# Second attention: the mask under the row maxima is added on TensorE by a matmul with the identity, and VectorE takes one plain maximum per head

### Which function is being tuned?

```python
def _L1_xattn_ref(q, k, v, mask, Wq, bq, Wk, bk, Wv, bv, Wo, bo):
    ...
    qh = proj(q, Wq, bq)
    kh = proj(k, Wk, bk)
    vh = proj(v, Wv, bv)
    scores = jnp.einsum('bhqd,bhkd->bhqk', qh, kh) / math.sqrt(D_K)
    scores = jnp.where(mask[:, None, :, :] == 0, -1000000000.0, scores)
    attn = jax.nn.softmax(scores, axis=-1)
    out = jnp.einsum('bhqk,bhkd->bhqd', attn, vh)
    concat = out.transpose(0, 2, 1, 3).reshape(B, -1, D_MODEL)
    return concat @ Wo.T + bo
```

### What was edited?

The scores for the maxima get the mask in PSUM: for each half of the queries an identity matmul of the bf16 mask opens the accumulation, and the scores are added to it, as `scores` does already with the mask of the transposed side. VectorE then reads both halves of the bank with a single negated maximum, where it added the mask and took the maximum in one instruction for each half. The multiplication by -1 on GpSimd, once a quarter, falls away, as does the scratch tile. The two halves belong to one head; a bank holds one head before and after.

```diff
@@ -1099,7 +1099,6 @@
-        masked_scores = sb("masked_scores", [P, 2, 2, S], BF16) if full_mask else None
@@ -1175,7 +1174,10 @@
                 else:
                     for t in range(2):
-                        i = pe.matmul(bank[:, t * S:(t + 1) * S], q_[:, t * P:(t + 1) * P], k_, start=True, stop=True)
+                        dst = bank[:, t * S:(t + 1) * S]
+                        if full_mask:
+                            pe.matmul(dst, c.identb[:, :], keys.maskq[:, t, :], start=True, stop=False)
+                        i = pe.matmul(dst, q_[:, t * P:(t + 1) * P], k_, start=not full_mask, stop=True)
                 i.then_inc(max_ready, 1)
@@ -1367,20 +1369,12 @@
-            if full_mask:
-                dve.wait_ge(keys.masks_made, 2)
             for h in range(H):
 
                 dve.wait_ge(max_ready, h + 1)
                 bank = c.psum[MAXB[h % 2]]
-                if full_mask:
-                    for t in range(2):
-                        i = dve.tensor_tensor_reduce(out=masked_scores[:, h % 2, t, :], in0=bank[:, t * S:(t + 1) * S],
-                                                     in1=keys.maskq[:, t, :], scale=1.0, scalar=NEG, op0=ALU.add,
-                                                     op1=ALU.max, accum_out=nmax[:, h // 8, t, h % 8:h % 8 + 1])
-                else:
-                    i = dve.tensor_reduce(nmax[:, h // 8, :, h % 8], bank[:, :].rearrange("p (t k) -> p t k", t=2),
-                                          AXX, ALU.max, negate=True)
+                i = dve.tensor_reduce(nmax[:, h // 8, :, h % 8], bank[:, :].rearrange("p (t k) -> p t k", t=2),
+                                      AXX, ALU.max, negate=True)
                 i.then_inc(max_read, 1)
@@ -1420,8 +1414,6 @@
                 at_least(pool, mT_ready, quarter)
-                if full_mask:
-                    chain(pool.tensor_scalar(src, src, -1.0, 1.0, ALU.mult, ALU.mult))
```

### What does the profiler show before the change?

One profiled execution on the slowest core, in us unless ns is written; L12 is line 12 of the kernel. 1 busy time (PEld: TensorE's weight loads), 2 busy tenths in 40 slices (PEclk: granted clock), 3 DMA queues, 4 the chain that ended last, 5 costly groups with the idle time before them and its releaser, 6 DMA issues. The chain is left out here.

```text
span 452.1 us, 8703 instructions; the slowest of 8 cores (441.5 to 452.1 us)
## 1 busy us (share of the span) xinstructions
PE 394.1 (87%) x3021; PEld 273.7 (61%) x3021; DVE 234.2 (52%) x749; ACT 267.2 (59%) x570; POOL 159.2 (35%) x350
## 2 busy tenths in 40 slices
PE   3697999999989869999968889978885878999996
PEld 1473656666556434889935538946632433689996
DVE  5785777777877341792738232257342552301133
ACT  5175888788877846866645646335621274898400
POOL 7346366456421115598733506412320020000000
PEclk9598999999999999989999999899988899988999
DMA  5524535635564007302039420033110000000000
GB/s 162 123 71 117 166 97 149 183 109 174 145 156 200 1 6 205 155 25 47 2 80 355 198 68 1 0 86 146 36 36 0 1 0 2 6 1 1 1 1 12
DMA packets 39793, 37.56 MB, mean 83 GB/s; under 512 B 3731, under 2 KB 36678, under 8 KB 38726
## 3 DMA queue, kind: packets, MB, share of 16 engines
q1 hardware_dynamic: 39750, 37.01, 27.3%
HBM read 29.78 MB, written 7.21 MB: 82 GB/s over the span
## 5 line engine op out<-in xcount | busy, mean ns | idle before, releaser
L701 DVE TENSOR_REDUCE a_nmax<-bank 128x2 f32<-128x512 f32 x128 | 82.4, 687 | 29.4 <-PE bank L417 29.0
L1664 PE MATMUL bank<-xnT,expert_weights 128*128 128x256 f32 x324 | 79.9, 404 | 0.5 <-ACT xnT L223 0.5
L636 ACT ACTIVATE a_probs<-bank 128x512 f32<-128x512 f32 x128 | 70.1, 609 | 13.9 <-PE bank L440 13.1
L1664 PEld LDWEIGHTS bank<-xnT,expert_weights 128*128 128x128 f32 x324 | 64.1, 202 | 13.4 <-issue 2.5
L1683 PE MATMUL bank<-expert_weights,f_hidden 128*128 128x128 f32 x452 | 53.7, 281 | 0.6 <-issue 0.6
L1683 PEld LDWEIGHTS bank<-expert_weights,f_hidden 128*128 128x128 f32 x452 | 53.4, 197 | 1.1 <-issue 0.7
L417 PE MATMUL bank<-ks,qs 96*128 96x256 bf16 x256 | 49.9, 276 | 4.2 <-DMA ks<-a_k_dram 3.2
L126 PE MATMUL bank<-identb 128*128 128x512 bf16 x167 | 47.1, 416 | 6.7 <-PEq L88 6.7
L440 PE MATMUL bank<-qs,ks 128*128 128x256 bf16 x256 | 49.2, 276 | 1.8 <-ACT qs L604 1.7
L1986 POOL TENSOR_TENSOR f_hidden<-ctxT 128x256 f32<-128x256 f32 x49 | 35.8, 744 | 19.4 <-ACT ctxT L1782 17.8
L458 PE MATMUL bank<-a_probs,vaug 128*32 128x256 f32 x512 | 34.9, 390 | 2.4 <-ACT a_probs L636 2.4
(11 more groups left out here) (337 smaller groups left out, 626.2 us busy)
## 6 DMA issues: line engine op xcount, KB each, us to landing
expert_weights<-in_f_weights SPq DMA_DIRECT2D x8, 1024.0 KB, 12.6
expert_weights<-in_f_weights SPq DMA_DIRECT2D x8, 792.0 KB, 5.9
ks<-a_k_dram SPq DMA_DIRECT2D x32, 96.0 KB, 3.5
expert_weights<-in_f_weights SPq DMA_DIRECT2D x4, 768.0 KB, 8.9
qs<-a_q_dram SPq DMA_DIRECT2D x14, 192.0 KB, 3.2
a_k_dram<-a_parts SPq DMA_DIRECT2D x8, 192.0 KB, 2.0
a_q_dram<-a_parts SPq DMA_DIRECT2D x7, 192.0 KB, 2.3
ks<-a_k_dram SPq DMA_DIRECT2D x6, 192.0 KB, 3.1
```

Source lines behind the costliest of these rows:

```text
L636: act.activation(probs[:, h % (2 * QUARTER), :], c.psum[SCB[(H * b + h) % len(SCB)]][:, :], ACT.Exp, scale=SCALE).then_inc(exp_done, 1)
L701: dve.tensor_reduce(nmax[:, h // 8, :, h % 8], c.psum[MAXB[h % 2]][:, :].rearrange("p (t k) -> p t k", t=2), AXX, ALU.max, negate=True).th ...
L1664: ins = pe.matmul(bank[:, k * OWN_COLUMNS:(k + 1) * OWN_COLUMNS], w[:, e, b, :], c.xnT[:, 0:OWN_COLUMNS], start=True, stop=True)
```

### How fast was the old version?

| | before |
|---|---|
| time, median of 3 runs | 444.57 us (443.18 to 445.52) |
| the profiled execution: time of its slowest core, the span of the profile | 452.1 us |
| spans of the 8 cores in it | 441.5 to 452.1 us |
| TensorE matmul, busy share of the span | 87% |
| VectorE | 52% |
| ScalarE | 59% |
| GpSimd | 35% |
| first to last read of the maxima in the second attention | 236.9 to 251.8 us |
| VectorE busy in 237 to 240 us | 3.00 of 3 us |
| granted TensorE clock in 232 to 262 us | 1.00 |

### What was expected?

The prediction took VectorE to bound the second attention's first eight heads, then TensorE's queue. It summed 0.4 + 1.8 - 0.4 = 1.8 us, lowered to 1.5 us slower: 446.1 us, range 444.0 to 447.8 us.

### Did it help?

The kernel now needs 0.53% more time.

| | before | after |
|---|---|---|
| time, median of 20 runs each, side by side | 445.72 us | 448.39 us |
| ratio | | 1.0053, 95% interval 1.0032 to 1.0074 |
| spans of the 8 cores in the profile | 441.5 to 452.1 us | 440.0 to 445.6 us |
| second attention: VectorE's first read of `x` in it to the first read in the next stage, median of 8 cores | 37.14 us | 39.22 us |

The kernel became 0.53% slower, about 2.4 us (0.0053 x 445.72; the two medians lie 2.67 us apart), where 1.5 us was forecast, and 448.39 us lies above the forecast range. Ratios here leave out slow executions: those in which the cores of one die ran at a lower granted clock and took longer, or which took over 1.5% longer than the fastest of the same kernel.

The account below looks back on a forecast made before the run.

Parts of the forecast that it names:

- TensorE's queue bounds the body: Second attention, after the first eight heads: two more matmuls per head lengthen busy TensorE by 0.23 us, 1.8 us in all.
- the lead costs 0.4 us net: First eight heads: late start and four heads slowed from 0.69 to 0.80 us, less 0.2 us from four others.
- The first maximum was to begin 0.23 us later: Start of the lead: TensorE's two more matmuls make head 0 ready 0.23 us later.
- the pace of 0.80 us forecast for heads 2 to 5: Lead, on TensorE per head: scores 0.23 us, masks 0.23 us and three stacking matmuls 0.34 us, above VectorE's 0.63 us.
- VectorE's gain was put at 0.06 us a head: Maxima on VectorE: a plain maximum takes 0.63 us a head, 0.06 us less than the masked pair's 0.69 us.
- gaps absorb 0.2 us of the body's cost: Second attention: about half of a 0.4 us deduction, for gaps that absorb the added TensorE work.
- GpSimd's missing negation gives 0.2 us: Last turn of maxima, which waits 0.21 us for GpSimd: about half of the 0.4 us deduction.
- some of the matmuls fall into waits for ScalarE: Second attention: some extra matmuls may hide in waits for ScalarE, so 1.8 us slower was stated as 1.5 us.
- the granted clock does not move: Whole kernel: the change should leave the granted clock as it was; no time was booked for it.
- the class slower by over 0.5%: Kernel time: outcome class of a slowdown above 0.5%, given a chance of 0.30.
- the class that had 0.64: Kernel time: outcome class of a change within 0.5%, given a chance of 0.64.

### Why was the prediction right in direction and too small?

In what follows the stage is the second attention, the lead its first part, in which VectorE takes the maxima of the first eight heads, and the body the part from the first exponential to the ninth, in which TensorE's queue holds the scores of both passes.

The main cause of the slowdown is the 32 added identity matmuls on TensorE. With the plain maxima on VectorE and without these matmuls the stage took 36.44 us; with them it took 39.22 us, so they cost 2.78 us, against 0.70 us that the plain maxima save (37.14 to 36.44 us). The net, 2.08 us of the stage, is 0.47% of the kernel, within the measured 0.32% to 0.74%. The split depends on the order in which the two are put in: beside the masked maxima the same matmuls cost 2.36 us (37.14 to 39.50 us), and with the matmuls there the plain maxima save only 0.28 us (39.50 to 39.22 us), as TensorE then sets the pace of most of the lead, 0.77 us a head, with either.

- **That TensorE's queue bounds the body, and two more matmuls per head lengthen it: right.** Forecast 1.8 us for eight heads. From the first exponential to the ninth the time went from 8.51 to 10.20 us, 1.69 us, and it did so in every kernel that had these matmuls there, whatever VectorE did. The exponentials, which ran in a block of three in 1.91 us, came to stand 0.88 us apart with ScalarE waiting for scores.
- **That the lead costs 0.4 us net: right in size, with both sides priced too low.** It cost 0.49 us. The first maximum was to begin 0.23 us later, and the matmuls made it 0.22 us later with either kind of maximum; the pace of 0.80 us forecast for heads 2 to 5 on TensorE was measured at 0.77 us. VectorE's gain was put at 0.06 us a head, from eight plain maxima in 5.06 us in another attention; with nothing in their way they take 4.87 us, 0.09 us a head less than the masked ones (5.59 us for eight). So the plain maxima alone saved 0.69 us of the lead, and the matmuls added to them cost it 1.18 us. That the two misses nearly cancel is luck.
- **That gaps absorb 0.2 us of the body's cost: right.** The body grew by 1.69 us instead of 1.8, and the rest of the stage gave 0.11 us back, 0.2 us in all. It is one wait of TensorE for ScalarE's exponentials, past the last scores for the maxima: two matmul starts stood 0.31 us apart there before and 0.11 us after.
- **That GpSimd's missing negation gives 0.2 us: wrong, and this is a step that failed.** I read the 0.21 us before the last turn of the maxima, put down to GpSimd, as time that a shorter chain would win. With one operation put back on GpSimd in each quarter the stage took 39.22 us, exactly as without. The gap of 0.21 us stays when the maxima lie ready 0.42 us ahead, and the profile then gives "issue" for it. Already in the kernel before, negation and all, they lay ready 0.26 us ahead.
- **That some of the matmuls fall into waits for ScalarE, from 1.8 us down to 1.5: wrong, and the second step that failed.** No row carried these 0.3 us. The one wait for ScalarE that took in added work, 0.2 us, had been taken off already. With 0.5 for the lead, 1.7 for the body and 0.1 given back, the sum is 2.1 us, and 2.08 us was there.
- **That the granted clock does not move: right in this stage.** It was 1.00 over the whole stage, on all eight cores of both profiles.
- **The forecast time of 446.1 us and its top of 447.8 us, where 448.39 us was measured: too low by their base as well.** They stood on a median of three runs, 444.57 us; twenty runs gave 445.72 us for the same kernel, 1.15 us more. Even the right sum, 2.1 us on 444.57, would have given 446.7 us. The kernel's time scatters more than this change is worth, and the range allowed too little for its own base. The 0.3 us between the stage's 2.08 us and the kernel's 2.4 us isn't explained by any row, and lies within the interval. The change of 0.53% fell into the class slower by over 0.5%, which had a chance of 0.30, though the interval of 0.32% to 0.74% reaches into the class that had 0.64.

### What carries over to other kernels?

A sum moved from one engine to another is a trade of pace in each stretch, not of busy time. Here VectorE was the slower engine only in the lead, and the matmuls made TensorE the slower one even there; in the body VectorE had waits to spare, so its relief bought nothing (8.51 us with the masked and with the plain maxima). The Trainium skill, "Perfetto Trace Analysis", section "Optimization Strategy", says that the most contended engine can change from one regime of a kernel to the next; this case's trace agrees, with VectorE busy in 3.00 of 3 us in the lead of the kernel before and waiting 0.74 us for scores in its body.

Before an idle time is booked as a gain, look whether the same length stands elsewhere with another releaser or with none, and how long before it the releaser was done. Here 0.21 us stood at another turn of the maxima with none, and a shorter chain won nothing. And take no discount off a sum unless a row carries it.

For an effect of half a per cent, measure the stage from one fixed event to the next on all cores. In the two kernels compared here that agreed within 0.05 us (in the kernel with identity matmuls and masked maxima within 0.13 us), while the kernel's time ranged from 443.05 to 448.26 us over 20 runs of the same program.

### What did the runs show of the hardware?

- A maximum over 512 elements in PSUM is recorded with 0.68 to 0.69 us, but eight in a row took 4.87 us, 0.61 us each. Two masked maxima over 256 elements, 0.42 us each by record with a read of the accumulator of 0.08 us, started 0.345 us apart, 0.69 us for the pair.
- Two identity matmuls of 128x256 bf16, each with its own weight load, lengthened TensorE's queue by 0.22 us at a granted clock of 1.00, 0.11 us each.
- The first plain maximum began 0.12 us sooner after the query parts were copied than the first masked one (0.49 against 0.61 us), with the same matmuls ahead of it. Why is open.
- TensorE's weight load behind a wait for GpSimd's maxima stood 0.21 us after the end of the one before it, whether the maxima had been ready for 0.14, 0.26 or 0.42 us.
